# Register loads of ScalarE for two slots at a time, behind a slot's first copy

## The chip, the cores and the metric

The kernel runs on one core of one Trainium2 chip. Its time is that of one execution on the device, in microseconds. Before the change it takes 1384.27 us, the median of three runs (1380.5 to 1385.77). Five engines run their own queues and meet by semaphores: TensorE (PE in the profile; PEld is its weight load), VectorE (DVE), ScalarE (ACT), GpSimd (POOL) and SyncE (SP), which only issues transfers here.

## The reference

The computation is a residual block of two graph layers over 6250 nodes with 128 features and 106,250 edges, sorted by destination.

```
h = relu(layernorm(x))
x = x + gcn(gcn(h, W1, b1), W2, b2)        # gcn: x @ W, rows weighted by degree, summed by dst
h = relu(layernorm(x))
C = 0.5 * (cos(w * pi / 5) + 1) * (w < 5)  # w: edge weight
W = (silu(edge_attr @ mlp_w1 + mlp_b1) @ mlp_w2 + mlp_b2) * C
agg = segment_mean((h @ lin1_w)[src] * W, dst)
x = x + silu(agg @ lin2_w + lin2_b) @ lin_w + lin_b
```

So there are three passes over the edges, each of which gathers rows of a node table by `src` and sums them by `dst`. In the first two the rows are only summed; in the third each is multiplied by a filter made from 64 edge attributes, and edges with a weight of 5 or more drop out.

## The kernel before

The edges lie in 208 groups of 512, a group in four chunks of 128. Sums by destination are done in two ways. Some groups are gathered: GpSimd issues four indirect transfers per group into a ring of four slots (L1116), VectorE makes a one-hot matrix of the destinations, TensorE multiplies (L2129, L2133), and VectorE adds the window to the accumulator (L1667). The other groups are counted, in 19 tiles of 28 chunks: for every chunk VectorE makes one-hot matrices of the sources (L1673, L1676), TensorE counts by three products into one of two halves of the PSUM tile `ps_count` (L2151), and ScalarE copies the counts into an adjacency matrix in SBUF (`copy_chunk`, L1268), at a column that depends on the data. TensorE then multiplies the node table by the matrix (`multiply`, L2197; 49 blocks, three bf16 parts each). Fifteen tiles are built in the first pass and kept in HBM for the second (`keep`, L859); a sixteenth is also built there, and the other three in the second pass.

Beside this the edges with a weight below 5 are packed for the third pass: TensorE multiplies a group's attributes by a selection matrix (`pack`, L2169, L2170), and ScalarE copies two pieces per group into a long tile `packed_T` (`pack_out`, L1318), again at places that depend on the data. Its eight runs are stored as they fill.

A planner written in Python sets the order. A pass is a list of slots, one per gathered group (103, 75 and 54 in the third pass). For each slot the plan says which chunks are made (`onehots`; they are counted and copied one slot later), which blocks are multiplied, which groups are packed (`packs`), which node blocks are finished. In the first pass a slot from 11 to 97 copies four to six chunks and packs one group, or two, or in three slots none; a tile's build takes five or six slots. In the second pass 36 of 75 slots copy two or three chunks, and most pack one group.

In a slot TensorE's queue holds, in this order: the window's sum, the counts of the first two chunks, the packs, then shares of the products with one more count behind each, then a node's products. The count of a chunk waits until the chunk two before it has been copied. ScalarE's queue holds: the register load of the columns of the slot's chunks (`chunk_columns`, L1254), that of the places of its packs (`packed_places`, L1305), the copies of the first two chunks, the pack copies, the copies of the other chunks, and smaller work (L1324 to L1371). A copy's place comes from a register, and the two loads fill these registers from the SBUF rows `chunk_at` (one value per chunk) and `pack_at` (two values per group). In the profile they stand as TENSOR_LOAD of ACTq, the sequencer of ScalarE.

```
act.wait_ge(chunk_counted, m + 1)
wait(act, chunk_copied, m)
nc.scalar.copy(adjacency[:, b, :, bass.ds(at, n)], ...).then_inc(chunk_copied, 1)
```

Of the kernel before, what the change touches and what calls it, by code (L numbers as in the profile page):

```python
# [13 lines left out]
ACTIVATION = mybir.EngineType.Activation  # L14
# [14 lines left out]
SPAN = 12  # L29
COLS = 232  # L30
USED = 224
TILE_GROUPS = 7
TILE_CHUNKS = TILE_GROUPS * CHUNKS
# [59 lines left out]
def gnn_kernel(nc, x, src, dst, edge_attr, edge_weight, W1, b1, W2, b2,  # L93
# [119 lines left out]
    SLOT_COUNT = [None] + [len(plan.groups) for plan in PLAN[1:]]  # L213
# [68 lines left out]
    at = -1  # L282
    for j in range(NB):
        at = max(at + 1, last_packed(j))
# [6 lines left out]
    with ExitStack() as ctx:  # L291
# [123 lines left out]
        fast = sb("fast", [1, 1])  # L415
        fast_i = sb("fast_i", [1, 1], I32)
        base_i = sb("base_i", [1, NG], I32)
        chunk_at = sb("chunk_at", [1, NT], I32)
# [95 lines left out]
        tested = sem("tested")  # L514
# [642 lines left out]
        def _(act):  # L1157
# [89 lines left out]
            nc.scalar.copy(inv_out, ps_pack[0:NB, 0:P]).then_inc(W12_ready, 1)  # L1247

            def chunk_columns(chunks):
                if not chunks:  # L1250
                    return []
                tile, first = chunks[0][1:]
                at = tile * TILE_CHUNKS + first
                _, columns = nc.values_load_multi_w_load_instructions(  # L1254
                    chunk_at[0:1, at:at + len(chunks)], engines=[ACTIVATION], min_val=0, max_val=COLS - SPAN,
                    skip_runtime_bounds_check_because="the fast path has been tested for it")
                return columns

            def copy_chunk(b, m, tile, q, at):

# [77 lines left out]
            def fast_path():  # L1338
                act.wait_ge(early_done, 1)
                act.wait_ge(table_stored, 16 * PARTS)  # L1340
                for c in (1, 2):
                    plan = PLAN[c]
                    if c == 2:
                        act.wait_ge(part_used[1], PARTS * len(KEPT))
                    for n in range(SLOT_COUNT[c]):
                        packs = plan.packs.get(n, [])
                        counted = plan.onehots.get(n - 1, [])
                        b = None if not counted else buffer_of(c, counted[0][1])
                        counted = list(zip(counted, chunk_columns(counted)))
                        places = packed_places(packs)  # L1350
                        if c == 1 and n < PARTS:
                            split_high(2 * n)
                            split_high(2 * n + 1)
                        for chunk, column in counted[0:2]:
                            copy_chunk(b, *chunk, column)
                        for place, q in enumerate(packs):
                            pack_out(q, packs, places[q], place)
                        for chunk, column in counted[2:]:
                            copy_chunk(b, *chunk, column)
                        if c == 2 and update_at(plan, n - 1) is not None:  # L1360
                            node_2(update_at(plan, n - 1))
                        for q in packs:
                            zero_behind(q)
                        if c == 1 and n < PARTS:
                            split_middle(2 * n)
                            split_middle(2 * n + 1)
                        if c == 1 and n in (PARTS, PARTS + 1):
                            if n == PARTS:
                                act.wait_ge(parts_ready, 2 * PARTS)
                            for part in range(ZERO_PARTS):  # L1370
                                zero_packed(n - PARTS, part)  # L1371
                    if c == 2:
                        if update_at(plan, SLOT_COUNT[2] - 1) is not None:
                            node_2(update_at(plan, SLOT_COUNT[2] - 1))
                        for j in plan.tail:
                            node_2(j)
                    for batch in batches(plan.packs.get(SLOT_COUNT[c], [])):
                        places = packed_places(batch)
                        for place, q in enumerate(batch):
                            pack_out(q, batch, places[q], place)  # L1380
                            zero_behind(q)

                act.wait_ge(late_loaded, LATE)
                silu(0, 0, hidden_bank(0))
                for h in range(PG):
                    if h + 1 < PG:
                        silu(h + 1, (h + 1) % 2, hidden_bank(h + 1))
                    if h - 2 in PACKED_UPDATES:
                        node_3(PACKED_UPDATES[h - 2])
                    for q in PLAN[3].packs.get(h, []):  # L1390
                        places = packed_places([q])
                        pack_out(q, [q], places[q], 0)
                        zero_behind(q)
                for h in (PG - 2, PG - 1):
                    if h in PACKED_UPDATES:
                        node_3(PACKED_UPDATES[h])
                for j in PACKED_TAIL:
                    node_3(j)
# [1068 lines left out]
```

## Time and profile before

| | |
|---|---|
| time, median of three | 1384.27 us |
| the profiled execution | 1380.9 us, of which its span 1379.2 us |
| TensorE busy | 1225.7 us (89% of the span), 12679 products |
| GpSimd | 980.8 us (71%) |
| VectorE | 923.7 us (67%) |
| ScalarE | 593.4 us (43%) |
| ScalarE's copies of counts, L1268 | 532, 354.5 us, 666 ns each |
| ScalarE's pack copies, L1318 | 346 from `ps_pack`, 81.4 us, 235 ns each |
| first pass, about | 65 to 640 us |
| second pass, about | 645 to 1045 us |

All numbers are from one profiled execution. Busy time counts the work of an engine; register loads, branches and semaphores are not in it. "Idle before" is the time in which an engine did nothing ahead of an instruction, with what ended it; where this is "issue", the engine waited for nothing that the profile shows. The chain of waits goes back from the last instruction of a stretch, at each step to what released it, and gives the shares of the time by line.

### The profile page before, as it was taken

The page shows a single profiled execution, that of the slowest core. Times are in us where ns is not written, and L with a number is a line of the kernel's source. Part 1 is how long each engine was busy: PE and PEld are TensorE (multiplying, and loading weights), DVE is VectorE, ACT ScalarE, POOL GpSimd, SP SyncE. Part 2 cuts the span into 40 slices and gives each one's busy share as a digit, 9 for nine tenths or more (in the row PEclk, how much of TensorE's full clock was granted, in tenths as well). Part 3 has the DMA queues.
Part 4 walks back from the last instruction along what each step waited for, and adds up shares of the span by engine and source line. Part 5 has one row for each costly group of instructions (what it writes and reads, how often), then busy time and mean ns, then how long its engine had stood idle before and what let it go on. Part 6 is the DMA issues. An engine that isn't in the chain of part 4 may idle for free.

```text
span 1379.2 us, 37086 instructions
## 1 busy us (share of the span) xinstructions
PE 1225.7 (89%) x12679; PEld 1072.5 (78%) x12679; DVE 923.7 (67%) x3252; ACT 593.4 (43%) x1324; POOL 980.8 (71%) x988
## 2 busy tenths in 40 slices
PE   5357999999999998995999999999995799999996
PEld 2246888888878887884899999999994577777774
DVE  7886777778778776875246666575455466777564
ACT  6757666566666665672034233143110232222221
POOL 9877777776767776773777766776676477777772
PEclk9956999999999999997799999999997699999997
DMA  5346666766676666667888689788797246645632
GB/s 142 97 123 176 198 205 216 215 199 202 194 210 196 187 193 198 199 190 202 240 253 256 192 253 280 191 266 245 212 270 176 68 108 158 148 121 138 141 98 56
DMA packets 259734, 255.63 MB, mean 185 GB/s; under 512 B 135605, under 2 KB 216298, under 8 KB 258647
## 3 DMA queue, kind: packets, MB, share of 16 engines
q1 hardware_dynamic: 219351, 170.82, 42.6%
q0 software_dynamic: 40192, 82.37, 22.7%
q8 instruction: 107, 1.75, 0.5%
q14 instruction: 84, 0.69, 0.2%
HBM read 179.85 MB, written 73.22 MB: 184 GB/s over the span
## 4 chain that ended last, share of the span: by engine, by line
PE 37%; POOL 23%; issue 14%; ACT 14%; ACTq 8%; DMA 2%; DVE 2%; SPq 1%; POOLq 0%; DVEq 0%
PE ps_product L2197 22%; POOL ring_parts L1116 19%; ACT adjacency L1268 12%; PE ps_banks L2151 5%; ACTq L1254 3%; ACTq L1305 3%; PE ps_pack L2169 2%; PE ps_banks L2133 2%; ACT packed_T L1318 2%; PE ps_pack L2170 1%; DMA ring_parts<-node_table,src_idx 1%; ACTq L1268 1%; POOL test_flags L1072 1%; POOL violations L1073 1%; PE ps_pack L2179 1%
## 5 line engine op out<-in xcount | busy, mean ns | idle before, releaser
L2197 PE MATMUL ps_product<-adjacency,table_parts 128*128 128x224 bf16 x4998 | 552.2, 261 | 0.3 <-DVE acc L1708 0.3
L1268 ACT CAST adjacency<-ps_banks 128x550 f32 (+1 forms) x532 | 354.5, 666 | 307.1 <-PE ps_banks L2151 213.0
L2197 PEld LDWEIGHTS ps_product<-adjacency,table_parts 128*128 128x128 bf16 x4998 | 476.5, 99 | 2.4 <-DVE acc L1708 0.6
L1116 POOL DMA_INDIRECT ring_parts<-node_table,src_idx x356 | 353.7, 994 | 153.6 <-issue 109.4
L1116 POOL DMA_INDIRECT ring_parts<-node_table_parts,src_idx x356 | 363.4, 1021 | 129.8 <-issue 105.4
L1116 POOL DMA_INDIRECT ring_parts<-node_table,packed_src x216 | 206.2, 955 | 89.5 <-issue 63.7
L2151 PE MATMUL ps_banks<-code_onehot,lo_onehot 128*128 128x400 bf16 (+2 forms) x1577 | 230.3, 266 | 37.2 <-ACT adjacency L1268 34.2
L2151 PEld LDWEIGHTS ps_banks<-code_onehot,lo_onehot 128*128 128x128 bf16 x1577 | 146.3, 116 | 99.2 <-issue 44.7
L1676 DVE TENSOR_SCALAR code_onehot<-code_iota,code_T 128x600 bf16<-128x600 bf16 x532 | 190.1, 382 | 49.4 <-PE ps_banks L2151 48.6
L1318 ACT COPY packed_T<-ps_pack 67x96 f32 x346 | 81.4, 235 | 186.5 <-PE ps_pack L2170 163.7
L2169 PE MATMUL ps_pack<-pack_onehot,edge_in 128*67 128x96 f32 x692 | 112.4, 259 | 10.7 <-ACT packed_T L1318 7.5
L1650 DVE TENSOR_TENSOR pack_onehot<-lo_iota,rank 128x384 f32<-128x384 bf16 x208 | 113.7, 552 | 7.5 <-PE ps_pack L2170 7.5
L2133 PE MATMUL ps_banks<-onehot,ring_parts 128*128 128x64 bf16 x1968 | 86.1, 195 | 19.7 <-DMA ring_parts<-node_table,src_idx 12.4
L1667 DVE TENSOR_TENSOR acc<-acc,ps_banks 128x64 f32 x178 | 39.3, 221 | 91.0 <-PE ps_banks L2133 44.5
L2133 PEld LDWEIGHTS ps_banks<-onehot,ring_parts 128*128 128x128 bf16 x1968 | 80.6, 99 | 23.2 <-issue 21.6
L2170 PE MATMUL ps_pack<-pack_onehot,edge_in 128*67 128x56 f32 x692 | 97.5, 224 | 0.0
L2169 PEld LDWEIGHTS ps_pack<-pack_onehot,edge_in 128*67 128x67 f32 x692 | 75.8, 147 | 12.2 <-issue 12.2
L1900 DVE TENSOR_TENSOR acc<-acc,ps_banks 128x64 f32 x216 | 47.9, 222 | 53.5 <-PE ps_banks L2337 31.5
L2170 PEld LDWEIGHTS ps_pack<-pack_onehot,edge_in 128*67 128x67 f32 x692 | 80.4, 145 | 0.0
L1886 DVE SCALAR_TENSOR_TENSOR ring_parts<-ps_banks,packed_dst,ring_parts 128x128 f32<-128x128 f32 x216 | 60.8, 343 | 27.8 <-PE ps_banks L2242 21.0
L1673 DVE TENSOR_TENSOR lo_onehot<-lo_iota,lo_T 128x512 bf16<-128x512 bf16 x133 | 55.7, 419 | 31.2 <-PE ps_banks L2151 30.5
L1643 DVE TENSOR_TENSOR onehot<-iota_b,rel 128x256 bf16<-128x256 bf16 (+1 forms) x178 | 73.1, 411 | 0.2 <-issue 0.2
(301 smaller groups left out, 1565.3 us busy)
## 6 DMA issues: line engine op xcount, KB each, us to landing
kept_tiles<-adjacency SPq DMA_DIRECT2D x105, 406.0 KB
adjacency<-kept_tiles SPq DMA_DIRECT2D x105, 406.0 KB
edge_in<-in_edge_attr_dram SPq DMA_DIRECT2D x207, 128.0 KB
packed_attr<-packed_T SPq DMA_DIRECT2D x8, 864.0 KB, 6.5
adjacency<-packed_attr SPq DMA_DIRECT2D x6, 1152.0 KB, 9.9
ring_parts<-node_table,src_idx POOLq DMA_INDIRECT x356
ring_parts<-node_table_parts,src_idx POOLq DMA_INDIRECT x356
node_table_parts<-table_parts SPq DMA_DIRECT2D x7, 672.0 KB, 4.0
```

The source lines that it names most:

```text
L1116: gps.indirect_dma_start(to, None, rows, bass.IndirectOffsetOnAxis(index, 0)).then_inc(gathered[s], 16)
L1268: nc.scalar.copy(adjacency[:, b, :, bass.ds(at, n)], count_columns(m, 0, n).rearrange("p n b -> p b n")).then_inc(chunk_copied, 1)
L1318: nc.scalar.copy(packed_T[:, run % 2, bass.ds(at[pair], PACK_WINDOW)], packed_columns(q, place, pair)).then_inc(packed_out, 1)
L1643: return vec.tensor_tensor(to, iota[:], of.unsqueeze(2).to_broadcast([P, CHUNKS, WINDOW]), ALU.is_equal)
L1650: vec.tensor_tensor(pack_onehot[:, q % 2, :, :], lo_iota[:, 0:PACK_WINDOW, :].rearrange("p w k -> p k w"), rank[:, q, :].unsqueeze(2).to_b ...
L1676: vec.tensor_scalar(code_onehot[:, m % CODE_SETS, :], code_iota[:], code_T[:].bitcast(F32)[:, at:at + 1], None, ALU.is_equal).then_inc(chu ...
L1886: last = vec.scalar_tensor_tensor(out=ring[:, s, k, :], in0=ps_filter[:, h % 2, k * P:(k + 1) * P], scalar=packed_cut[:, CHUNKS * h + k:CH ...
L2133: last = mm(to, ring_parts[:, s, k, part * F:(part + 1) * F], onehot_b[:, half, k, :], start=(k == 0 and part == 0), stop=(k == CHUNKS - 1 ...
L2151: return mm(count_columns(m, at, last - first), left(n), code.rearrange("p (n b) -> p n b", b=HIGH), start=start, stop=stop)
L2169: mm(to, edge_in[:, s, k + 1, :], pack_onehot[:, q % 2, k + 1, :], start=True, stop=False)
L2170: last = mm(to[:, 0:PACK_FIRST], edge_in[:, s, k, :], pack_onehot[:, q % 2, k, 0:PACK_FIRST], start=False, stop=True)
L2197: product = mm(ps_product[:, 0:USED], table_parts[:, k, part, :], adjacency[:, buffer_of(c, tile), k, 0:USED], start=(k == 0 and part == 0 ...
```

## The change

`chunk_columns` takes the chunks of several slots and does one load per tile among them; it returns the columns by chunk number. A slot no longer loads its own columns and places ahead of its copies. Before slot 0 the columns of slots 0 and 1 and the places of slot 0 are loaded. Then each slot, behind its first copy, loads for the two slots that follow it: in an odd slot their columns, in an even slot their places. A slot without counted chunks does the load without a copy ahead of it. The second copy, the pack copies and the others come behind the load. The packs between the passes and those of the third pass load as before.

```diff
--- before.py
+++ after.py
@@ -1247,14 +1247,15 @@
             nc.scalar.copy(inv_out, ps_pack[0:NB, 0:P]).then_inc(W12_ready, 1)
 
             def chunk_columns(chunks):
-                if not chunks:
-                    return []
-                tile, first = chunks[0][1:]
-                at = tile * TILE_CHUNKS + first
-                _, columns = nc.values_load_multi_w_load_instructions(
-                    chunk_at[0:1, at:at + len(chunks)], engines=[ACTIVATION], min_val=0, max_val=COLS - SPAN,
-                    skip_runtime_bounds_check_because="the fast path has been tested for it")
-                return columns
+                loaded = {}
+                for tile in dict.fromkeys(tile for _, tile, _ in chunks):
+                    own = [(m, q) for m, of, q in chunks if of == tile]
+                    at = tile * TILE_CHUNKS + own[0][1]
+                    _, columns = nc.values_load_multi_w_load_instructions(
+                        chunk_at[0:1, at:at + len(own)], engines=[ACTIVATION], min_val=0, max_val=COLS - SPAN,
+                        skip_runtime_bounds_check_because="the fast path has been tested for it")
+                    loaded.update({m: column for (m, _), column in zip(own, columns)})
+                return loaded
 
             def copy_chunk(b, m, tile, q, at):
 
@@ -1342,21 +1343,34 @@
                     plan = PLAN[c]
                     if c == 2:
                         act.wait_ge(part_used[1], PARTS * len(KEPT))
+
+                    def columns_of(slots):
+                        return chunk_columns([chunk for n in slots for chunk in plan.onehots.get(n - 1, [])])
+
+                    def places_of(slots):
+                        return packed_places([q for n in slots if n < SLOT_COUNT[c] for q in plan.packs.get(n, [])])
+
+                    columns, places = columns_of((0, 1)), places_of((0,))
                     for n in range(SLOT_COUNT[c]):
                         packs = plan.packs.get(n, [])
                         counted = plan.onehots.get(n - 1, [])
                         b = None if not counted else buffer_of(c, counted[0][1])
-                        counted = list(zip(counted, chunk_columns(counted)))
-                        places = packed_places(packs)
                         if c == 1 and n < PARTS:
                             split_high(2 * n)
                             split_high(2 * n + 1)
-                        for chunk, column in counted[0:2]:
-                            copy_chunk(b, *chunk, column)
+                        for chunk in counted[0:1]:
+                            copy_chunk(b, *chunk, columns[chunk[0]])
+                        if n % 2:
+                            next_columns, next_places = columns_of((n + 1, n + 2)), {}
+                        else:
+                            next_columns, next_places = {}, places_of((n + 1, n + 2))
+                        for chunk in counted[1:2]:
+                            copy_chunk(b, *chunk, columns[chunk[0]])
                         for place, q in enumerate(packs):
                             pack_out(q, packs, places[q], place)
-                        for chunk, column in counted[2:]:
-                            copy_chunk(b, *chunk, column)
+                        for chunk in counted[2:]:
+                            copy_chunk(b, *chunk, columns[chunk[0]])
+                        columns, places = {**columns, **next_columns}, {**places, **next_places}
                         if c == 2 and update_at(plan, n - 1) is not None:
                             node_2(update_at(plan, n - 1))
                         for q in packs:
```

## Rows read from the trace of the kernel before

**Rows 1.** Busy time (and instruction count) of each engine by stretch, then clock, DMA.
```profile
140.00:625.00 485.00, 453.16 (x5358) 400.81 (x5356) 371.07 (x1257) 311.09 (x608) 357.42 (x351) 0.99 0.66 199
645.00:1005.00 360.00, 350.87 (x4196) 343.07 (x4196) 203.45 (x778) 98.56 (x255) 251.20 (x256) 0.97 0.82 236
```

**Rows 2.** Chain that ended last, 140 to 625 us: shares; one piece (start, us, what).
```profile
by line: ACT adjacency L1268 31.4%; PE ps_product L2197 13.2%; issue 12.9%; ACTq L1254 9.2%; PE ps_banks L2151 8.7%; ACTq L1305 7.5%; ACT packed_T L1318 3.9%; ACTq L1268 2.4%; PE ps_banks L2133 1.7%; PE ps_pack L2169 1.6%; ACTq L1318 1.1%; 
...
389.05 3.80 ACTq L1254
```

**Rows 3.** Groups of ScalarE instructions by line, 140 to 625 us.
```profile
L1268 ACT CAST adjacency<-ps_banks 128x550 f32 x411 | 273.6, 666 | 162.9 <-PE ps_banks L2151 80.0 <-issue 43.1 <-ACT adjacency L1268 39.7
```

**Rows 4.** Timeline of ScalarE (start, us, what): one slot; a tile's second slot.
```profile
420.32 0.67 ACT L1268 CAST adjacency<-ps_banks 128x550 f32 x1 [1.20 <-PE ps_banks L2151]
421.16 0.62 ACT L1268 CAST adjacency<-ps_banks 128x550 f32 x1 [0.17 <-ACT adjacency L1268]
...
422.20 0.67 ACT L1268 CAST adjacency<-ps_banks 128x550 f32 x1
...
423.85 0.69 ACT L1268 CAST adjacency<-ps_banks 128x550 f32 x1 [0.17 <-ACT adjacency L1268]
425.68 0.68 ACT L1268 CAST adjacency<-ps_banks 128x550 f32 x1 [1.15 <-PE ps_banks L2151]
...
302.90 0.68 ACT L1268 CAST adjacency<-ps_banks 128x550 f32 x1 [0.16 <-PE ps_banks L2151]
306.59 0.80 ACT L1268 CAST adjacency<-ps_banks 128x550 f32 x1 [3.00 <-issue]
```

**Rows 5.** Single register loads: ns min/median/max, start; chunk columns, then places.
```profile
L1254 ACTq TENSOR_LOAD <-chunk_at x1: 319/319/319, 361.3 to 361.3; - x1
...
L1254 ACTq TENSOR_LOAD <-chunk_at x1: 546/546/546, 460.6 to 460.6; - x1
...
L1254 ACTq TENSOR_LOAD <-chunk_at x1: 1117/1117/1117, 418.5 to 418.5; - x1
...
L1254 ACTq TENSOR_LOAD <-chunk_at x1: 1330/1330/1330, 485.6 to 485.6; - x1
...
L1254 ACTq TENSOR_LOAD <-chunk_at x1: 2988/2988/2988, 302.9 to 302.9; - x1
...
L1254 ACTq TENSOR_LOAD <-chunk_at x1: 4407/4407/4407, 388.4 to 388.4; - x1
...
L1305 ACTq TENSOR_LOAD <-pack_at x1: 486/486/486, 419.7 to 419.7; - x1
...
L1305 ACTq TENSOR_LOAD <-pack_at x1: 891/891/891, 282.5 to 282.5; - x1
```

**Rows 6.** Chain that ended last, 313 to 320 us, pieces (start, us, what).
```profile
315.17 0.57 PE ps_product L2197 x6
...
316.03 0.86 PE ps_product L2197 x9
316.89 0.24 PE ps_node L2207 x2
317.13 0.35 PE ps_banks L2133 x12
317.48 0.58 PE ps_banks L2151 x6
```

**Rows 7.** Who waited for whom (us, times, longest): TensorE, VectorE; GpSimd to 637, to 311.
```profile
PE ps_banks L2151 <- ACT adjacency L1268: 29.2, 38, 4.4
...
DVE code_onehot L1676 <- PE ps_banks L2151: 47.4, 69, 2.5
...
POOL ring_parts L1116 <- issue: 106.0, 333, 2.0
POOL ring_parts L1116 <- PE ps_banks L2133: 24.4, 25, 5.7
...
POOL ring_parts L1116 <- issue: 38.7, 127, 0.3
POOL ring_parts L1116 <- PE ps_banks L2133: 0.9, 3, 0.3
```

## The prediction

> **What bounds the kernel now.** I read the busy times by stage first. The change acts where ScalarE copies counted chunks in every slot: slots 12 to 97 of the first pass, the stretch from 140 to 625 us. There ScalarE is busy 311 of 485 us and TensorE 453 [rows 1], so no engine is full. The second pass is TensorE's: 351 of 360 us, with ScalarE at 99. Next the chain of waits over the stretch [rows 2]: ScalarE's copies hold 31.4%, and the two register loads, lines 1254 and 1305, 16.7%, which is 81 us. So the stretch mostly ends late by ScalarE, with TensorE close behind (its products and counts hold 22%).
>
> How much do the loads cost? Ahead of its 411 copies ScalarE idles 162.9 us [rows 3]. A copy inside a slot waits 0.17 us [rows 4]; 325 are such, 55 us. The other 108 us stand before the 86 first copies of a slot. Without loads these would wait 0.17 too, so 93 us are lost, 1.1 us per slot.
>
> One slot shows how [rows 4]. Its fifth copy starts at 423.85, the next slot's first at 425.68: 1.83 us, where copies inside the slot are 0.79 to 0.85 apart. The load of five columns starts with the last copy and takes 1.12 us, that of the places 0.49 [rows 5]; some 0.2 us of hand-over follow. So a load does run beside the copy just started, but only for one spacing: what is hidden is about 0.61 us, and each microsecond beyond it holds up the queue.
>
> **What a load costs.** This decides the case [rows 5]. Which slot a load serves gives its length: five columns take 1.117 us (at 418.5), six 1.330 (485.6); two places 0.486, four 0.891: 0.21 us per value, with 0.07 on top. A tile's first four columns take 0.319 (361.3) and its first five 0.546 (460.6), so a whole four read at once costs 0.25. Loads are not priced by the piece, then: putting two slots in one load saves the 0.07 and little else. No load of over six values is in the trace. I use 0.07 + 0.21 per value, and 0.25 per four where the first value begins a four (an estimate). The bounds are 0.21 for every value past the first four, and one load's price, 1.33, for any length.
>
> The Trainium skill (Runtime: NRT & Kernel Launch, Instruction fetch mechanics) states some 200 ns per register even for bulk loads. By that no four would be cheaper, the fifteen loads below that begin on one would hold up 1.35 to 1.98 us, and the pitch sum would stand 16 us higher; four columns in 0.319 us speak against it.
>
> **The change, part by part.** Before, each slot has two loads at its boundary. After, an odd slot loads the columns of the next two slots behind its first copy, an even one their places. The plan gives these lengths for the 43 odd slots 11 to 95 (held-up time = load less 0.61): twelve of 9 values off a four (1.35), eight of 10 (1.56), three of 11 (1.77), three and two that straddle two tiles (0.86, 1.07), and fifteen of 9 to 12 that begin on a four (eight 0.17, two 0.21, four 0.38, one 0.59). Of the 43 even ones 28 load four places (0.29), twelve six (0.71), three two (0). That is 59 us held up; the old loads, by the same prices, 71. ScalarE alone would gain 12 us.
>
> TensorE takes some of it back. The load at the boundary now runs while TensorE ends the slot: last products 0.57 or 0.86, a node's product 0.24 in about every second slot, window 0.35, next count 0.29 [rows 6], 1.6 us on average after the last count. Moved behind the first copy, the load no longer covers that. TensorE's own work in a five-chunk slot, by these rows, is five counts 1.45, one pack some 0.57 (like six products; it has no row of its own here), products 3 x 0.57 and 0.72, node 0.2, window 0.35: 5.0 us. The slot takes 5.36 now (420.32 to 425.68 [rows 4]). Count from a slot's first count: the first copy starts 0.1 later, the second 0.84 + D after it, the third 1.04 on, 0.65 long; the fifth count needs it gone and ends 0.34 later, at 2.97 + D; the next slot's first count is 1.56 behind, at 4.53 + D. So the new pitch is the larger of 5.0 and 4.53 + D:
> - the 41 slots with D up to 0.29: 5.0, gain 0.36 each, -14.8; the four of 0.38 likewise, -1.4;
> - 0.59 and 0.71 (13 slots): -0.24 and -0.12 each, together -1.7;
> - 0.86 and 1.07: +0.1 and +0.5;
> - 1.35, 1.56, 1.77: +0.52 x 12, +0.73 x 8, +0.94 x 3: +14.8.
> Sum -2 us. Even slots gain and odd ones give it back.
>
> The rest of the 93 us, 22, is from loads drawn out by transfers: 2.99 us for a six-column load, 3.00 us of idle before the copy [rows 4, 5], in the second slot of a tile, fifteen times; and over 4 us in three slots where a run of packed columns is stored (4.41 is one of them). Two of these three have no column load at that moment afterwards, and in six of the fifteen tiles only places are loaded in that slot. I count -9; the bounds are -22 (all gone) and +19 (below).
>
> Other edits are nothing: loads ahead of slot 0 lie before ScalarE's first work, and in slots 0 to 10 the gathers set the pace (POOL issues with 0.3 us gaps, waiting for TensorE 0.9 us in all until 311 [rows 7]); in the second pass TensorE's 351 of 360 us cover ScalarE; the third keeps its loads. If that cover were gone, 36 column loads of at most 1.3 us would be at stake there. No DMA is issued by ScalarE, and no wait is added. What moves is what is queued behind the load: second copy, pack copies, later copies, and so TensorE's third and fourth counts.
>
> Sum: -2 - 9 = -11 us. The profiled execution took 1380.9 (span 1379.2 and 1.7 around it); so 1370 against it. It was 3.4 below the median of three, 1384.3, which puts the forecast at **1373**.
>
> **Rivals.**
> - *The load is hidden whole.* If a merged load cost no more than one, D stays under 0.72 and TensorE loses its 29.2 us of waits for copies [rows 7]. POOL then limits: beyond its 0.3 us gaps it waited 24 + 6 us, so its gathers cannot end more than some 30 us sooner. Gain 27, 1357. For it: on the chain the loads hold 81 us. Against: 0.21 us with every value. 14%. The Trainium skill (DMA: Bandwidth & Descriptors, Latency and other measured facts) has a floor of about 600 ns for a register load, amortised by unrolling; by that rule halving the loads would pay like this. Loads of 0.319 and 0.486 us lie below that floor.
> - *No change.* In a long load only the first four are cheap: the fifteen that begin on a four then hold up 0.76 to 1.39 instead of 0.17 to 0.59, 7 us more by the same pitch, total -4; if none of their fours is cheap, 16 more, total +5. So 1380 to 1389. For it: no aligned load beyond six is in the trace. VectorE could not be what holds it: it waits 47 us on TensorE's counts alone [rows 7]. 31%. A load split into several instructions by the compiler belongs here.
> - *Slower.* The 23 long loads off a four take 2 us and more; starting behind the first copy they end when the slot's edge rows and a tile's stores move, and are drawn out like the 2.99 us one (1.66 over its quiet price). At 0.9 us each that is +21 and the nine saved do not come: -2 + 21 = +19, 1403. It decides from about 0.5 us per long load. For it: the drawn-out loads cluster where stores run. Against: ordinary slots show none. 17%.
>
> **How the numbers follow.** Forecast 38%, hidden whole 14%, no change 31%, slower 17%. Within 0.5% (7 us, what a measurement can tell) is 1377 to 1391. Faster is the forecast, less a little at its edge, and the first rival: 0.50; same 0.33; slower 0.17. The range goes from the first rival, 1355, to halfway into the slower one, 1394; the forecast's own is 1366 to 1379.
>
> **What would show it.** Right: half as many loads of columns in the first pass, those of 9 to 11 values off a four near 2.0 to 2.4 us and of 9 on a four near 0.8; ScalarE's first copies waiting for TensorE's counts, its second ones for "issue" of 1.4 us and more in odd slots; pitch 5.0 in even slots, 5.9 in odd. Wrong: long loads near 1 us (then 1357), or loads of 9 on a four near 1.4; TensorE waiting for copies as long as before; the second pass longer or shorter by more than 3 us.

## The result, and the profile after

The changed kernel takes 1406.68 us (median of 4 runs, 1401.58 to 1410.67), the kernel before 1382.81 (also four runs, one more than ahead of the prediction): a ratio of 1.0179, 95% interval 1.0151 to 1.0207. It is slower by 24 us, above the range of the prediction.

The profiled execution of the changed kernel has a span of 1399.8 us against 1379.2. The first copy of slot 11 starts at 133.9 in it (134.1 before), that of slot 97 some 23 us later than before. So the whole loss lies in slots 11 to 96 of the first pass, the stretch that the prediction dealt with, and that is where to look. In the rows below it is 23 us longer, so 140 to 648 stands against 140 to 625, and 668 to 1028 against 645 to 1005 [rows 1].

Busy time and count of each engine (TensorE, its weight loads, VectorE, ScalarE, GpSimd) by stretch, kernel after:

```profile
140.00:648.00 508.00, 460.74 (x5385) 407.54 (x5386) 374.70 (x1262) 312.33 (x614) 355.34 (x350) 0.98 0.64 190
668.00:1028.00 360.00, 351.25 (x4203) 343.78 (x4204) 203.25 (x777) 98.23 (x255) 251.51 (x256) 0.97 0.83 237
```

The work is the same: ScalarE is busy 312 us, 311 before, and TensorE 461 against 453 in a stretch 23 us longer, at a granted clock of 0.98 against 0.99. What grew is mostly the waiting. The second pass kept its length, as the prediction had it.

ScalarE's copies by line (busy, mean ns, then the idle time ahead of them), and who waited for whom, kernel after, 140 to 648 us:

```profile
L1269 ACT CAST adjacency<-ps_banks 128x550 f32 x415 | 275.7, 664 | 187.9 <-PE ps_banks L2165 101.3 <-ACT adjacency L1269 47.5 <-issue 39.2
```

```profile
POOL ring_parts L1116 <- issue: 104.0, 307, 3.5
...
DVE code_onehot L1690 <- PE ps_banks L2165: 75.9, 82, 5.7
POOL ring_parts L1116 <- PE ps_banks L2147: 48.9, 43, 7.4
...
PE ps_banks L2165 <- ACT adjacency L1269: 41.2, 46, 5.6
```

The idle time ahead of the copies rose from 162.9 to 187.9 us [rows 3], by 25 us, about the 23 that the stage lost. It goes down the line: TensorE waits 41.2 us for copies instead of 29.2, VectorE 75.9 for counts instead of 47.4, GpSimd 48.9 instead of 24.4 for windows [rows 7]. The longest entries, 5.6, 5.7 and 7.4 us, say that a part of it comes in a few large pieces.

Where are the pieces? The timeline of ScalarE (start, us, what, idle time ahead), first an ordinary odd slot, then slot 69, the first of a tile; kernel after:

```profile
187.48 0.62 ACT L1269 CAST adjacency<-ps_banks 128x550 f32 x1 [0.32 <-PE ps_banks L2165]
189.87 0.62 ACT L1269 CAST adjacency<-ps_banks 128x550 f32 x1 [1.76 <-PE ps_banks L2165]
...
474.65 0.62 ACT L1269 CAST adjacency<-ps_banks 128x550 f32 x1 [0.78 <-PE ps_banks L2165]
480.95 0.68 ACT L1269 CAST adjacency<-ps_banks 128x550 f32 x1 [5.68 <-issue]
```

Single register loads of the columns (ns min/median/max, start): the ones behind the copies at 187.48 and 474.65, that of slot 11 and that of slot 81; then a load of places in slot 22, the first of a tile, and those of slots 12 and 14:

```profile
L1254 ACTq TENSOR_LOAD <-chunk_at x1: 2198/2198/2198, 187.5 to 187.5; - x1
...
L1254 ACTq TENSOR_LOAD <-chunk_at x1: 6101/6101/6101, 474.7 to 474.7; - x1
...
L1254 ACTq TENSOR_LOAD <-chunk_at x1: 6271/6271/6271, 133.9 to 133.9; - x1
...
L1254 ACTq TENSOR_LOAD <-chunk_at x1: 6348/6348/6348, 550.2 to 550.2; - x1
...
L1306 ACTq TENSOR_LOAD <-pack_at x1: 2880/2880/2880, 203.6 to 203.6; - x1
...
L1306 ACTq TENSOR_LOAD <-pack_at x2: 900/1111/1322, 147.1 to 158.7; - x2
```

The first load, ten columns off a four, takes 2.20 us: 0.07 + 10 x 0.21 = 2.17, the forecast price. The second is one column longer and takes 6.10. Both stand between a slot's first and second copy; the idle time named "PE" at 189.87 is covered by the load too, which ends at 189.7. In slot 69 SyncE stores the tile that has just been finished. Its DMA issues (start, us, what), kernel after:

```profile
473.89 1.11 SPq L859 DMA_DIRECT2D kept_tiles<-adjacency  x2
475.05 0.46 SPq L817 DMA_DIRECT2D node_table<-row_space  x1
475.56 1.14 SPq L841 DMA_DIRECT2D edge_in<-in_edge_attr_dram  x1
476.74 1.04 SPq L859 DMA_DIRECT2D kept_tiles<-adjacency  x2
```

Two stores of 406 KB go out 0.8 us ahead of the slot's first copy and two more within 3 us. That is the same in the kernel before; new is that a load now starts with that first copy, in the middle of them, and that the slot's other four copies wait behind it.

### The profile page after: what moved, and what is told of

Same layout as the page of the kernel before. It is cut to its first block, busy times and chain, and to the rows that moved or that the text cites. A ratio compares the mean times of both kernels' runs of the same rounds, so it can differ in the third digit from the quotient of the medians.

```text
span 1399.8 us, 36956 instructions
## 1 busy us (share of the span) xinstructions
PE 1226.7 (88%) x12679; PEld 1073.8 (77%) x12679; DVE 924.9 (66%) x3252; ACT 590.5 (42%) x1324; POOL 979.0 (70%) x988
## 3 DMA queue, kind: packets, MB, share of 16 engines
q1 hardware_dynamic: 219351, 170.82, 41.9%
## 4 chain that ended last, share of the span: by engine, by line
PE 47%; POOL 20%; issue 11%; ACT 8%; ACTq 6%; DVE 5%; DMA 2%; SPq 1%; DVEq 0%; POOLq 0%
PE ps_product L2211 26%; POOL ring_parts L1116 16%; PE ps_banks L2165 9%; ACT adjacency L1269 6%; ACTq L1254 4%; PE ps_banks L2147 3%; PE ps_pack L2183 3%; PE ps_pack L2184 2%; ACTq L1306 2%; PE ps_pack L2193 1%; DMA ring_parts<-node_table,src_idx 1%; POOL test_flags L1072 1%; ACT packed_T L1319 1%; POOL violations L1073 1%; DVE code_onehot L1690 1%
## 5 line engine op out<-in xcount | busy, mean ns | idle before, releaser
L2183 PEld LDWEIGHTS ps_pack<-pack_onehot,edge_in 128*67 128x67 f32 x692 | 76.1, 147 | 11.4 <-issue 11.2
L1900 DVE SCALAR_TENSOR_TENSOR ring_parts<-ps_banks,packed_dst,ring_parts 128x128 f32<-128x128 f32 x216 | 60.8, 343 | 30.0 <-PE ps_banks L2256 20.6
```

The source lines that it names most:

```text
L1900: last = vec.scalar_tensor_tensor(out=ring[:, s, k, :], in0=ps_filter[:, h % 2, k * P:(k + 1) * P], scalar=packed_cut[:, CHUNKS * h + k:CH ...
L2183: mm(to, edge_in[:, s, k + 1, :], pack_onehot[:, q % 2, k + 1, :], start=True, stop=False)
```

## The experiments

Theory A: the place costs. Behind the first copy a load holds up the second, and TensorE's tail at the slot's end no longer runs beside it. Theory B: the length costs. Both were tried first, by doing one half of the change at a time. Later theory S came in: the stores of the moment draw a load out, that is, make it take longer than its quiet price, the time that it takes with no store near.

**The merge alone: merge_ahead.** Two slots per load, one kind per slot, ahead of the first copy:

```diff
+                        if n % 2:
+                            columns = {**columns, **columns_of((n, n + 1))}
+                        else:
+                            places = places_of((n, n + 1))
...
                         for chunk in counted[0:1]:
                             copy_chunk(b, *chunk, columns[chunk[0]])
-                        if n % 2:
-                            next_columns, next_places = columns_of((n + 1, n + 2)), {}
-                        else:
-                            next_columns, next_places = {}, places_of((n + 1, n + 2))
...
```

> The merge alone: an odd slot loads the columns of itself and the next slot, an even slot the places of both, but ahead of the slot's first copy, where the old loads stood. Theory A (the place costs: behind the first copy a load stands ahead of the second copy, and TensorE's tail of some 1.6 us no longer runs beside it): the long loads of 2.0 to 2.4 us replace old pairs of 1.6 us, +0.4 to +0.8 in 23 slots (+13 us), even slots with only 0.9 us of places fall to TensorE's own pace, -0.1 to -0.3 in 43 (-9): within 0.5% of the kernel before, 1376 to 1390. Theory B (the length costs: loads of 9 to 11 values off a four are long and are drawn out to 6 us, wherever they stand): nearly the whole loss returns, 1395 to 1410, with loads of over 5 us in the trace.

Measured: 1375.28, ratio 0.9952 (0.9927 to 0.9977), 0.7 us below theory A's range. Theory B falls: the long loads stand in this kernel too, one of them drawn out to 6.2 us, and it is 0.5% faster than before.

**The move alone: move_only.**

```diff
...
-                        if n % 2:
-                            next_columns, next_places = columns_of((n + 1, n + 2)), {}
-                        else:
-                            next_columns, next_places = {}, places_of((n + 1, n + 2))
+                        next_columns, next_places = columns_of((n + 1,)), places_of((n + 1,))
```

> The move alone: every slot loads the next slot's columns and places behind its first copy, in two short loads of some 1.1 and 0.5 us. Theory A (the place costs): held up 1.6 - 0.6 = 1.0 us ahead of each second copy, pitch 4.53 + 1.0 = 5.5 against 5.36, +0.15 to +0.3 in 86 slots, +13 to +25 us: 1396 to 1408, every odd and even slot alike at 5.4 to 5.7. Theory B (the length costs): no load of over six columns, so the three loads of 6 us and the 0.7 us per long load are gone; within 0.5% of the kernel before, 1376 to 1390.

Measured: 1410.44, ratio 1.0219 (1.0184 to 1.0254), 2 us above theory A's range. By the spacing of first copies, 26 ordinary odd slots took 7.9 us more than before and 25 ordinary even ones 7.1, 0.3 each. (Ordinary are the slots 11 to 96 that are neither the first nor the second of a tile, nor among the five around the stores of packed columns: 31, 32, 55, 56 and 82.) So the place costs; what makes it cost so much was still open.

**One kind alone: places_only.** Places behind the first copy of even slots, columns ahead of each slot's first copy:

```diff
...
+                        columns = columns_of((n,))
...
-                        if n % 2:
-                            next_columns, next_places = columns_of((n + 1, n + 2)), {}
-                        else:
-                            next_columns, next_places = {}, places_of((n + 1, n + 2))
+                        next_places = {} if n % 2 else places_of((n + 1, n + 2))
...
```

> One part alone: the places are loaded for two slots behind the first copy of an even slot, as in the changed kernel; the columns of each slot are loaded ahead of its first copy, as before. Theory A (what stands behind the first copy is paid for, what stands ahead of it lies beside TensorE's tail): odd slots lose 0.5 us of places at the boundary, pitch from 5.3 to 5.0 to 5.1, even slots have them held up by 0.3 to 0.7 and come out even: 43 x -0.2 = -9 us, and with the 6 us loads gone 1368 to 1380. Rival (any load behind the first copy costs, by its being there): even slots alone lose 0.3 to 0.5 us, +13 to +20, 1391 to 1403.

Measured: 1377.98, ratio 0.9985 (0.9962 to 1.0008). Loads of places behind the first copy cost nothing that can be measured, though some are drawn out here too (2.85 us in slot 34). The loss came with the columns.

**Whole fours: fours_after and fours_before.** The price rows of the trace before [rows 5] said that a whole four costs 0.25 us and each value off one 0.21. These kernels read only whole fours, the first with the changed kernel's places, the second with the places of the kernel before (a slot's own loads, ahead of its first copy):

```diff
...
-                    own = [(m, q) for m, of, q in chunks if of == tile]
-                    at = tile * TILE_CHUNKS + own[0][1]
+                    own = [(m, q) for m, of, q in chunks if of == tile and m not in fetched]
+                    if not own:
+                        continue
+                    (m0, q0), last = own[0], own[-1][1]
+                    ahead = min(TILE_CHUNKS, (last // 4 + 1) * 4)
+                    at = tile * TILE_CHUNKS
...
-                        chunk_at[0:1, at:at + len(own)], engines=[ACTIVATION], min_val=0, max_val=COLS - SPAN,
+                        chunk_at[0:1, at + q0:at + ahead], engines=[ACTIVATION], min_val=0, max_val=COLS - SPAN,
...
-                    pack_at[0:1, batch[0] * CHUNKS:(batch[-1] + 1) * CHUNKS].rearrange(
-                        "a (n t) -> a n t", t=2)[:, :, 0], engines=[ACTIVATION],
+                    pack_at[0:1, batch[0] * CHUNKS:(batch[-1] + 1) * CHUNKS], engines=[ACTIVATION],
...
```

> The changed kernel with every load rounded to whole fours: a column load begins at the first column of the tile not yet loaded and ends at the end of a four, a place load reads four neighbouring values per packed group of which two are used. As many loads, at the same places. By the price per four (0.25 each) an odd slot's load takes 0.55 to 0.85 us and an even one's 0.55 to 0.85, held up 0 to 0.25. Theory A and theory B both lose the 0.7 us of the 23 long loads, -16 us against the changed kernel. If drawing out goes by the time that a load takes when quiet, the 6 us loads shrink too (-10 to -14): 1376 to 1382, or with pitches at TensorE's 5.0 to 5.25 down to 1370. If drawing out goes by the moment (transfers of a tile's start and of the packed store) whatever the length, the three loads stay at 5 to 6 us: 1388 to 1394.

> The kernel before (each slot's own loads ahead of its first copy) with the loads rounded to whole fours as in the other one. A slot's two loads then take some 0.3 to 0.55 each, 0.6 to 1.1 together instead of 1.6, with 0.6 of it beside the last copy: the boundary is left to TensorE's tail, pitch 5.36 to 5.0 to 5.25, -0.1 to -0.36 in 86 slots, -9 to -30 us, less what drawn-out loads keep. Theory A: 1355 to 1374, faster than fours_after, since TensorE's tail hides the loads here. Theory B: as fours_after, within 5 us.

Measured: fours_after 1359.84, ratio 0.9859 (0.9815 to 0.9903); fours_before 1364.67, 0.9883 (0.9847 to 0.9918). Both beat both kernels, and fours_after by more than any theory gave it. Theory A's order, the place ahead being the better one, did not show. All column loads of fours_after in one row, and two loads of places:

```profile
L1260 ACTq TENSOR_LOAD <-chunk_at x72: 306/547/2507, 80.9 to 922.0; - x72
...
L1313 ACTq TENSOR_LOAD <-pack_at x1: 547/547/547, 142.2 to 142.2; - x1
L1313 ACTq TENSOR_LOAD <-pack_at x1: 782/782/782, 153.6 to 153.6; - x1
```

One four takes 0.31, two 0.55, three 0.78. Eight neighbouring places take 0.55 where the four wanted ones among them, with a gap between each, took 0.90 in the kernel after; twelve 0.78 where six took 1.31. So a load is a row of reads of some 0.21 to 0.24 us each, and a read takes a whole four or, off a four or with gaps, one value. What ends the gain, by who waited for whom and by busy time, fours_after:

```profile
POOL ring_parts L1116 <- issue: 102.1, 335, 0.3
...
PE ps_banks L2171 <- ACT adjacency L1276: 5.0, 8, 1.7
```

```profile
140.00:598.00 458.00, 443.27 (x5370) 406.71 (x5369) 371.70 (x1259) 311.60 (x609) 353.79 (x343) 0.99 0.69 209
```

TensorE hardly waits for copies now (5.0 us). GpSimd is busy 353.8 of 458 us and idle 102.1, never over 0.3 at a time: 456 of 458. Its gathers have become the bound.

**The stores, one slot later: keep_later, and the control before_keep_later.**

```diff
-                plan.keeps.setdefault(at[t + 1] + 1 + i // 2, []).append((t, i))
+                plan.keeps.setdefault(at[t + 1] + 2 + i // 2, []).append((t, i))
```

> The changed kernel with the stores of a finished tile issued one slot later by SyncE, nothing else moved. Theory S (these stores draw out the register loads of the moment): in a tile's first slot the loads fall to their quiet price, above all the two of eleven columns at slots 11 and 69, from 6.3 and 6.1 us to some 2.4; in the tile's second slot they grow instead, the column loads of slots 17, 23, 29, 35, 75, 87 and 93 from 2.0 to 2.6 us to 3 to 6. The time is the difference of the two, 1400 to 1422. Rival (something else of the tile's first slot draws them out, such as edge rows, gathers or VectorE's clearing): the long loads stay in slots 11 and 69 and the time within 0.5% of the changed kernel, 1400 to 1413.

> The kernel before with the stores of a finished tile issued one slot later, nothing else moved. It is the control for the changed kernel with the same edit (1383.8): what is left between the two is the cost of the loads' place without four stores at once. In the kernel before, the loads at the end of a tile's first slot take 1.6 to 3.5 us where 1.6 is quiet, over fifteen tiles some 15 us in all. Theory S (four stores at once draw the loads out): half of it or more goes, 1362 to 1372, and the loads' place then costs the changed kernel 12 to 20 us even without the bunched stores. Rival (the loads at the boundary only meet the next pair of stores, at 5 to 6 us of the slot, instead of the last one): no change, 1376 to 1388, and the whole loss of the changed kernel is from its loads meeting the stores.

Measured: the changed kernel with this edit 1383.80, ratio 1.0016 (0.9991 to 1.004); the kernel before with it 1378.01, 0.9985 (0.9961 to 1.0009). The edit takes 22.9 us from the one; the 3.5 that it takes from the other, is within the noise, as the interval holds 1. Between the two kernels with the edit 5.8 us are left. Theory S held for the first slots. That the second slots would pay for it was wrong, and so was the half of the fifteen microseconds that I had expected the kernel before to win: its time stayed in the rival's range. Column load and DMA issues around slot 69, keep_later:

```profile
L1254 ACTq TENSOR_LOAD <-chunk_at x1: 3045/3045/3045, 461.3 to 461.3; - x1
```

```profile
461.94 0.37 SPq L841 DMA_DIRECT2D edge_in<-in_edge_attr_dram  x1
462.35 1.00 SPq L859 DMA_DIRECT2D kept_tiles<-adjacency  x2
469.43 0.38 SPq L841 DMA_DIRECT2D edge_in<-in_edge_attr_dram  x1
469.86 0.98 SPq L859 DMA_DIRECT2D kept_tiles<-adjacency  x2
```

The first pair now goes out 1.0 us behind the start of the load instead of 0.8 ahead of it, the second 7.5 us after the first; the load falls from 6.10 to 3.05 us. The fifteen loads of the tiles' first slots took 41.9 us together in the kernel after and take 17.5 here (sums of the single rows): 24.4 us, about what the edit gives back. The slots themselves, from first copy to first copy, fall from 102.6 to 78.3 us together.

**The moment or the number: keep_pair_first and keep_four_later.** Keep_later had changed two things, when stores go out and how many at once.

```diff
-                plan.keeps.setdefault(at[t + 1] + 1 + i // 2, []).append((t, i))
+                plan.keeps.setdefault(at[t + 1] + (1, 3, 4, 5)[i // 2], []).append((t, i))
```

> The changed kernel; of a finished tile's seven stores the first two go out where they did, some 0.7 us ahead of the first copy of the next tile's first slot, the others one slot later than before, so the second pair no longer follows within 3 us. Theory M (the moment decides: whatever is stored when the load starts holds it up): the loads of first slots still take 1.5 to 4 us, drawn out by two stores instead of four, half of the loss or more stays: 1392 to 1404. Theory N (the number decides: four stores at once, 1.6 MB in 5 us, fill the DMA engines): the loads fall to their quiet 0.9 to 2.8 as with all stores later: 1380 to 1389.

Measured: 1397.88, ratio 1.0154 (1.0095 to 1.0213), in theory M's range and outside theory N's.

```diff
-                plan.keeps.setdefault(at[t + 1] + 1 + i // 2, []).append((t, i))
+                plan.keeps.setdefault(at[t + 1] + (2, 2, 3, 4)[i // 2], []).append((t, i))
```

> The changed kernel with a finished tile's first four stores issued together one slot later, some 1.6 us behind the first copy of the next tile's first slot, and so behind its register load. Theory M: the loads of first slots take their quiet price (0.9 to 1.0 for the short ones), only those of eleven columns, 2.4 us long, are caught at their end; 1380 to 1390. Theory N: four at once still draw out what meets them, the eleven column loads at slots 11 and 69 to 4 us and more, and the copies' loads of the second slots; 1392 to 1406.

Measured: 1435.89, ratio 1.0403 (1.037 to 1.0437), slower than either theory allowed. The loads of slots 29 and 69 in keep_pair_first; then in keep_four_later those of slot 11, of slot 28, the first of a tile, and of slot 29, and the DMA issues around the last two:

```profile
L1254 ACTq TENSOR_LOAD <-chunk_at x1: 1957/1957/1957, 239.1 to 239.1; - x1
...
L1254 ACTq TENSOR_LOAD <-chunk_at x1: 4253/4253/4253, 470.4 to 470.4; - x1
```

```profile
L1254 ACTq TENSOR_LOAD <-chunk_at x1: 2409/2409/2409, 135.3 to 135.3; - x1
...
L1306 ACTq TENSOR_LOAD <-pack_at x1: 894/894/894, 238.9 to 238.9; - x1
...
L1254 ACTq TENSOR_LOAD <-chunk_at x1: 6177/6177/6177, 243.7 to 243.7; - x1
```

```profile
239.49 0.94 SPq L841 DMA_DIRECT2D edge_in<-in_edge_attr_dram  x2
240.47 2.58 SPq L859 DMA_DIRECT2D kept_tiles<-adjacency  x4
244.62 0.38 SPq L841 DMA_DIRECT2D edge_in<-in_edge_attr_dram  x1
245.05 1.90 SPq L859 DMA_DIRECT2D kept_tiles<-adjacency  x2
```

The moment counts for most. With two stores the fifteen loads of first slots still take 38.7 us together, against 41.9 with four and 17.5 with none. The number shows in the longest: with two stores ahead of it slot 69's load takes 4.25 us; with two ahead and two more while it runs, 6.10; eleven columns take 2.41 when quiet. In keep_four_later the loads of first slots are quiet (17.5 us), as theory M had it: a load of 0.89 is over when the stores are issued, 1.6 us after its start. But the packets of the four stores (3248 bytes each) are still moving when slot 29's load begins, 3.2 us after the first issue, two more stores join them, and nine columns that take 1.96 when quiet take 6.18. The eight odd slots that come second in their tile (slot 81 left out) last 89.5 us together, against 52.5 in the kernel after.

**Whole fours and the merge, or the bad moments left out: fours_merge, fours_best.** fours_merge is merge_ahead with the fours of above. fours_best is fours_before, but loads ahead of the first copies of a tile's first slot and around the packed stores, so that no load falls where the stores run:

```diff
-                        columns = {**columns, **columns_of((n,))}
-                        places = places_of((n,))
+                        first = c == 1 and counted and counted[0][2] == 0
+                        until = n + (3 if n + 1 in plan.ends and c == 1 else 2 if first else 1)
+                        columns.update(columns_of(range(n, until)))
+                        places.update(places_of([s for s in range(n, until) if s not in placed]))
+                        placed.update(range(n, until))
```

> Two slots per load, one kind per slot, ahead of the slot's first copy, and rounded to whole fours: an odd slot reads two or three fours of columns (0.55 to 0.8 us), an even one two or three of places (the same), all of it beside the last copy and TensorE's tail. Theory A: all slots at TensorE's pace as in fours_before, one load less per slot: 1356 to 1366, at or below fours_before's 1365. Loads drawn out to 2 us and more in the second slot of a tile remain and are what is left of the cost: some 10 to 15 of them in the trace.

> The loads of fours_before, ahead of each slot's first copy, but none at the moments when loads were drawn out: the first slot of a tile also loads the second one's columns and places, ahead of its first copy and so before the finished tile is stored, and likewise around the three stores of packed columns. If the stores draw the loads out (theory S) and the place ahead of the first copy is free (theory A), a tile's first slot falls from 6.3 us to the 5.0 to 5.5 that it takes in fours_after, 10 x 0.8 to 1.3 us: 1350 to 1358, below both kernels and fours_after's 1360. If the slot is long for another reason (the copies' own waits at a tile's start), it stays at 1361 to 1366.

Measured: 1362.50, ratio 0.9860 (0.9833 to 0.9886), and 1365.21, 0.9896 (0.9863 to 0.993). In fours_best the longest load of the stretch is 1.21 us, and nothing came of it.

**Fours, and the stores later.** The edit of keep_later in three of these kernels: fours_after_keep_later, fours_merge_keep_later, fours_before_keep_later.

> The changed kernel with loads rounded to whole fours and the stores of a finished tile one slot later. In the rounded one (1359.8) the loads of a tile's first slot still took 0.9 to 2.5 us, held up 0.3 to 1.9, some 12 us over fifteen tiles. Theory S: they fall to 0.55 to 0.8, first slots from 5.0 to 5.9 down to 4.3 to 5.0, -8 to -13 us less 2 or 3 in the second slots: 1347 to 1355. Rival (few reads are hardly drawn out, so there is nothing to win): 1356 to 1364.

> Two slots per load, ahead of the first copy, rounded to whole fours, and the stores of a finished tile one slot later. Without the last edit it takes 1362.5, with loads of 1.3 to 2.8 us at the end of each tile's first slot. Theory S: those fall towards 0.8, first slots from 6.0 to 6.5 down to 5.0 to 5.5, -8 to -13 us: 1349 to 1356. Rival (boundary loads meet the next pair of stores): 1359 to 1366.

> The kernel before with its own short loads rounded to whole fours and the stores of a finished tile one slot later. Without the last edit 1364.7, with loads of 1.7 to 2.5 us at the end of a tile's first slot. Theory S: as for the merged one, -8 to -13: 1351 to 1358. Rival: 1361 to 1368.

Measured: 1361.93 (0.9864, 0.9834 to 0.9893), 1362.22 (0.9883, 0.984 to 0.9926) and 1363.88 (0.9869, 0.9841 to 0.9897). No gain, as the rivals had it: seven kernels with whole fours lie between 1360 and 1365, whatever the place of the loads and stores. All seven show the bound of fours_after: from 140 to 598 us GpSimd has no gap over 0.3 us between its gathers. Which of the seven is fastest these runs don't tell.

## Why the prediction was wrong

The sum was -2.5 us for the pace of the slots, which the prediction rounds to -2, and -9 for drawn-out loads. I set the spacing of first copies (from a slot's first to the next slot's, slots 11 to 96) against it, by groups of slots. "Stores later" is keep_later against before_keep_later. The forecast is that of the pace alone.

| slots, by what they load | forecast | after - before | stores later |
|---|---|---|---|
| 23 odd, 9 to 11 columns off a four | +14.8 | +30.2 | +20.6 |
| 15 odd, beginning on a four | -5.3 | +0.4 | -2.9 |
| 5 odd, two tiles | +0.6 | +0.4 | +0.5 |
| 43 even, places | -12.6 | -7.6 | -15.3 |
| sum | -2.5 | +23.3 | +3.0 |

The same sums by where stores run:

| slots | forecast | after - before | stores later |
|---|---|---|---|
| 15 first of a tile | -2.8 | +6.5 | -7.7 |
| 14 second of a tile, without 81 | +3.2 | +5.7 | +5.6 |
| slot 81 | +0.5 | +2.9 | +4.9 |
| 5 around packed stores | -0.1 | -1.1 | -2.7 |
| 51 ordinary | -3.2 | +9.2 | +2.9 |

Point by point:

- **What bounds the stage, and the price of a load: right.** 9, 10 and 11 columns off a four took 1.96 to 2.4 us, 9 on a four 0.78, four places 0.90, six 1.31. The Trainium skill (Runtime: NRT & Kernel Launch, Instruction fetch mechanics) states some 200 ns per register; the 0.21 per value off a four agrees, the 0.31 for a whole four does not.
- **The pace of the slots: the mechanism right, the size off by 12 us.** In the ordinary slots, where the changed kernel's loads are at their quiet price, it is +9.2 instead of -3.2. The eleven loads of nine off a four in ordinary and second slots cost 0.76 each instead of 0.52, the eight of ten 0.80 instead of 0.73. The eleven odd slots that begin on a four, outside the tiles' first, came out at +0.1 each, not at -0.24 to -0.36. A slot's pitch with nine columns is nearer 4.7 + D than 4.53 + D, and the kernel before lay nearer 5.25 (5.3 in slots with a node) in the median of its ordinary slots with five chunks than at the 5.36 of the one slot that I took for all. The last column gives only +2.9 for these slots, but the kernel before is not quiet there: by the prediction's prices its column loads of slots 11 to 97 are drawn out by 28.9 us together, and by 29.4 with the stores later, when more of it falls in ordinary slots.
- **The drawn-out loads: the step that failed in its mechanism.** I counted -9, since two of the three loads at packed stores would be gone and in six of the fifteen tiles the second slot would load only places. I looked for where the old load would be missing, and not for what the new one would meet. In every tile's first slot there is now a load with the first copy, while stores are under way, and nothing covers it. Together the first slots, slot 81 and the five around packed stores came out at +8.3 instead of -2.4 for their pace: the term is some +11, not -9. Three column loads carry it: slots 11 and 69 are +11.2 by themselves and slot 81 +2.9, while the other thirteen first slots came out at -4.7: in the kernel before the loads at the end of such slots were drawn out (2.99 us at the end of slot 40 [rows 5]). By the pair with the stores later the term would be 23.3 - 3.0 = +20.3, but that pair leaves loads drawn out on both sides. With the pace of the ordinary slots, 12 us off, this makes most of the miss.
- **"Slower", 1403: nearest in time, by luck, and wrong in its place.** It had the 23 long loads drawn out at 0.9 us each. Ordinary ones were not: 2.20 us for ten, as quiet. It is the first slots, with short loads of places as well (2.88 us for four places), and two loads of eleven columns that took some 3.8 us too much each (2.41 in keep_four_later, where slot 11's met no store). One of nine in slot 81 took 6.35 and stayed at 6.02 in keep_later; there a run of packed columns is stored, and four stores of the tile still go out within 3 us of each other. No run parts the two.
- **"Hidden whole", 1357: wrong for this change, right about the limit.** Where the loads do become short, 1360 is reached, and GpSimd's 0.3 us gaps are what is left, as the rival said.
- **What would show it:** half as many loads came (133 column loads before, 76 after); the second pass stayed; TensorE waited longer for copies, 41.2 us, which is one of the signs that I had named for a wrong prediction.

What stays open: why a store stretches a load. By the DMA packets of the traces, more than two packets of a tile's stores at a time ran beside slot 69's load for 4.6 of its 6.10 us in the kernel after, 2.6 of 4.25 in keep_pair_first and 0.2 of 3.05 in keep_later. But in slot 93 of the kernel after they ran beside it for 1.6 us, and its nine columns took 1.97, as when quiet. So stores under way are not the whole condition, and the path on which they meet a load is not shown.

## What to carry to other kernels

Before a load of registers is moved, look at what the DMA queues do at its new place, not only at what engines do: a load that reads value by value can take three times as long there. Make loads read whole fours first; fewer, longer loads were worth 0.5% at best here, whole fours 1.0 to 1.4%. And where an edit puts a load behind the first instruction of a slot, count on paying what is longer than the instruction beside it and than the slack of the slot: the cover of the slot's end is gone. Nine columns, 1.35 us over the copy, cost 0.76 us a slot here.

## What the runs showed of the hardware

ScalarE's register loads and its copies answer differently to transfers. Copies took 666 ns in the mean before [rows 3] and 664 in keep_four_later, while a load went from 1.96 to 6.18 us there. The 60 copies of that trace that ran wholly beside packets of the stores took 672 ns in the mean and 624 in the median, the 254 beside none 656 and 624. ScalarE's copies by line, keep_four_later, 140 to 650 us:

```profile
L1269 ACT CAST adjacency<-ps_banks 128x550 f32 x394 | 261.6, 664 | 200.6 <-PE ps_banks L2165 93.4 <-issue 59.8 <-ACT adjacency L1269 47.4
```

The Trainium skill (SBUF — State Buffer, SBUF: two separate sides) says that engine ports and DMA ports are apart, so that a compute operation and a DMA cannot slow each other. The copies agree. The register loads behave as if they stood on the DMAs' side. The Trainium skill (Runtime: NRT & Kernel Launch, Instruction fetch mechanics) calls the register loads that it prices at 200 ns uncached AXI; the ones of this kernel read SBUF, and no run here shows their path.

A load of eleven reads that met four stores took 0.55 us per read (6.10), with two 0.39 (4.25), and 0.22 when quiet (2.41). With whole fours the same columns are two reads, 0.55 us in slot 11 and 1.15 in slot 69 of fours_after. That is up to 0.57 per read, so a read is still drawn out there; with two of them little time is lost.
